# Storing the bfloat16 attention product instead of xmid, and forming xmid again during the second product

**Trace summary.** The page is one execution under the profiler, slowest core; times in us unless marked ns, Lnnn a source line. Parts: engine busy times, 40 slices in busy tenths (PEclk is TensorE's granted clock), DMA queues, the critical chain, the costliest instruction groups (busy, mean ns, idle before and its releaser), DMA issues.

```text
span 1050.0 us, 22850 instructions; the slowest of 8 cores (1042.3 to 1050.0 us)
## 1 busy us (share of the span) xinstructions
PE 976.0 (93%) x9168; PEld 864.9 (82%) x9168; DVE 462.4 (44%) x793; ACT 323.0 (31%) x932; POOL 87.2 (8%) x164
## 2 busy tenths in 40 slices
PE   2569999999999999999997889999999999999994
PEld 1458888887888888888986778888888888888884
DVE  6986666686666677765765520000000000003444
ACT  4961111111111111112755542222222222225554
POOL 0021000000000000000010002011111110010010
PEclk9659999999999999999998999999999999999997
DMA  8999999999999999998999955954433445557899
GB/s 274 326 272 254 257 249 240 245 250 251 264 252 231 229 247 260 255 260 219 305 233 288 276 106 79 166 82 81 64 64 68 67 67 81 83 86 254 296 314 335
DMA packets 40505, 216.03 MB, mean 206 GB/s; under 512 B 5184, under 2 KB 5712, under 8 KB 22736
## 3 DMA queue, kind: packets, MB, share of 16 engines
q0 software_dynamic: 21392, 82.36, 44.5%
q1 hardware_dynamic: 16704, 117.51, 33.8%
q10 hardware_dynamic: 2304, 14.69, 3.4%
HBM read 250.76 MB, written 31.46 MB: 269 GB/s over the span
## 4 chain that ended last, share of the span: by engine, by line
PE 79%; DMA 12%; DVE 3%; issue 3%; ACT 1%; DVEq 0%; SPq 0%; ACTq 0%
PE pm L327 76%; DMA stage<-mw 5%; DMA xmid<-stage 4%; DMA stage<-x 3%; DMA mo<-x 1%; PE pm L387 1%; DVE bnst L465 1%; DVE psj L489 1%; PE pt L313 1%; ACT fm L782 0%; PE pk L364 0%; PE pk L321 0%; ACT wr L853 0%; DVE fm L616 0%; DVEq L904 0%
## 5 line engine op out<-in xcount | busy, mean ns | idle before, releaser
L327 PE MATMUL pm<-wr,fm 128*128 128x256 bf16 x7936 | 890.7, 274 | 1.9 <-DVE wr L503 1.2
L327 PEld LDWEIGHTS pm<-wr,fm 128*128 128x128 bf16 x7936 | 773.7, 98 | 94.8 <-issue 3.2
L789 ACT ACTIVATE junk<-mo 128x256 bf16<-128x256 bf16 x128 | 53.3, 416 | 354.7 <-DVE mo L509 354.3
L489 DVE TENSOR_REDUCE psj<-stage 128x64 bf16<-128x2048 int32 x64 | 145.9, 2281 | 6.2 <-DMA stage<-mw 5.7
L595 DVE TENSOR_REDUCE st<-acc 128x2 f32<-128x32 f32 x8 | 1.5, 182 | 319.5 <-ACT junk L816 319.5
L810 ACT ACTIVATE mo<-pm 128x256 bf16<-128x256 f32 x128 | 49.1, 383 | 268.5 <-PE pm L387 268.5
L509 DVE SCALAR_TENSOR_TENSOR mo<-pm,mo 128x256 bf16<-128x256 f32 x128 | 53.9, 423 | 111.0 <-PE pm L327 110.9
L503 DVE TENSOR_TENSOR wr<-wr,bm 128x1024 int32<-128x1024 int32 x64 | 78.4, 1225 | 8.0 <-DMA wr<-bw 1.0
L257 POOL DMA_DIRECT2D wr<-bw x64 | 34.6, 558 | 412.2 <-PE pm L327 314.3
L782 ACT COPY fm<-pt 128x1024 bf16<-128x1024 bf16 x64 | 62.2, 1012 | 21.3 <-PE pt L313 20.7
L257 POOL DMA_DIRECT2D wr<-bu x60 | 33.8, 577 | 390.7 <-PE pm L387 317.6
(11 more groups left out here) (69 smaller groups left out, 345.4 us busy)
## 6 DMA issues: line engine op xcount, KB each, us to landing
stage<-mw SPq DMA_DIRECT2D x64, 1024.0 KB, 14.0
wr<-bw POOLq DMA_DIRECT2D x64, 512.0 KB, 26.0
wr<-bu POOLq DMA_DIRECT2D x60, 512.0 KB, 12.9
mo<-x SPq DMA_DIRECT2D x16, 1024.0 KB, 15.9
stage<-x SPq DMA_DIRECT2D x16, 1024.0 KB, 13.9
xmid<-stage ACTq DMA_DIRECT2D x14, 1024.0 KB, 15.4
fm<-xmid POOLq DMA_DIRECT2D x8, 1024.0 KB, 14.6
y<-stage SPq DMA_DIRECT2D x7, 1024.0 KB, 9.7
```

The source lines that it names most:

```text
L327: ins = e.matmul(bank[:, 0:NS], fm[:, i * 4096 + k * 128:i * 4096 + (k + 1) * 128], slot(4 * t + c)[:, u * NS:(u + 1) * NS], start=(k == 0 ...
L489: e.tensor_reduce(out=psj[:, (q % 4) * 64:(q % 4 + 1) * 64], in_=mslot(q).rearrange("p (g w) -> p g w", w=32), axis=AX.X, op=ALU.add).then ...
L789: e.activation(junk[:, :], moblk(j, i), AF.Square, accum_out=accq(j, i)).then_inc(a_q, 1)
```

**Old kernel.**

| | before |
|---|---|
| median of 3 runs | 1054.93 us (1054.84 to 1055.53) |
| profiled execution, its own time | 1051.65 us |
| its span, slowest core | 1050.0 us (cores 1042.3 to 1050.0) |
| TensorE busy (matmul) | 976.0 us, 93% |
| VectorE busy | 462.4 us, 44% |
| ScalarE busy | 323.0 us, 31% |
| memory read, written | 250.76 MB, 31.46 MB |
| chain that ended last | PE 79%, DMA 12%, DVE 3%, issue 3% |

**Computes.**

```python
def _L0_attn_ref(data, mask, weight, bias):
    bm = mask.reshape(Nb, BH, Kb, BW).sum(axis=(1, 3)) > 0          # 32x32 blocks
    w = (weight.reshape(Nb, BH, Kb, BW) * bm[:, None, :, None]).reshape(N, K)
    return einsum('bsk,nk->bsn', data, w) + bias

def _L0_ffn_ref(x, W_up, gate_w, expert_bias, lora_A, lora_B):
    top1 = argmax(x @ gate_w.T + expert_bias, axis=-1)
    base_out = einsum('bth,oh->bto', x, W_up)
    z = einsum('nh,erh->ner', x, lora_A)
    d = einsum('ner,ehr->neh', z, lora_B)
    return base_out + einsum('neh,ne->nh', d, one_hot(top1))

xmid = x + _layernorm(_L0_attn_ref(_layernorm(x), mask, weight, bias))
y = xmid + _layernorm(_L0_ffn_ref(_layernorm(xmid), ...))
```

**Patch.** The residual in `stage` is no longer stored in the middle. Instead, ScalarE stores the bfloat16 product of rows 0 to 6 from `mo`: columns of tiles 0 to 13 after block (13, i), the last two tiles after block (15, i). The squares, which overwrite the product, wait for these stores to land. The load of x into `stage` no longer waits for a store. After the middle, SyncE loads x and the product back in 28 pieces of 128 x 1,024, two in flight; VectorE forms xmid in place, and SyncE stores it. The last weight tile waits for the last of these stores and moves in the load order from behind tile 18 to behind tile 28; tile 18 no longer waits for the eleventh residual half.

```diff
...
+            def load_back(p):
+                i, u = p // 4, p % 4
+                if p >= 2:
+                    e.wait_ge(d_rs[p % 2], 16 * (p // 2))
+                e.dma_start(out=rx(p), in_=i_x[i * 128:(i + 1) * 128, u * 1024:(u + 1) * 1024]).then_inc(d_rx[p % 2], 16)
+                if u == 0:
+                    e.wait_ge(d_am[i], 16)
+                    e.wait_ge(d_at[i], 16)
+                e.dma_start(out=ra(p), in_=d_att[i * 128:(i + 1) * 128, u * 1024:(u + 1) * 1024]).then_inc(d_ra[p % 2], 16)
+
+            def store_xmid(p):
+                i, u = p // 4, p % 4
+                e.wait_ge(v_rc, p + 1)
+                e.dma_start(out=d_xmid[i * 128:(i + 1) * 128, u * 1024:(u + 1) * 1024], in_=rx(p)).then_inc(d_rs[p % 2], 16)
...
                         e.wait_ge(v_n3, 2 * (i - 2) + h + 1)
                         e.wait_ge(a_sq3, 2 * (i - 2) + h + 1)
-                        e.wait_ge(d_xm[s], 16 * (i // 2))
                     e.dma_start(out=xhalf(i, h),
...
+            e.wait_ge(v_n3, 2 * (TC - 1))
+            e.wait_ge(a_sq3, 2 * (TC - 1))
+            load_back(0)
+            load_back(1)
+            for p in range(4 * (TC - 1)):
+                store_xmid(p)
+                if p + 2 < 4 * (TC - 1):
+                    load_back(p + 2)
...
                 if t == 2 * JN - 1:
                     if c == 0:
-                        e.wait_ge(d_xm[0], 16 * 4)
-                        e.wait_ge(d_xm[1], 16 * 4)
-                        e.wait_ge(v_n3, 14)
-                        e.wait_ge(a_sq3, 14)
+                        for b in range(2):
+                            e.wait_ge(d_rs[b], 16 * 2 * (TC - 1))
...
-            for t in list(range(3, JN + 3)) + [2 * JN - 1] + list(range(JN + 3, 2 * JN - 1)):
-                if t == JN + 2:
-                    e.wait_ge(v_res, 11)
+            for t in list(range(3, 2 * JN - 3)) + [2 * JN - 1, 2 * JN - 3, 2 * JN - 2]:
...
             c2_all()
+            for p in range(4 * (TC - 1)):
+                i, u = p // 4, p % 4
+                e.wait_ge(d_rx[p % 2], 16 * (p // 2 + 1))
+                e.wait_ge(d_ra[p % 2], 16 * (p // 2 + 1))
+                e.scalar_tensor_tensor(out=rx(p), in0=ra(p), scalar=s2(R, i, 1), in1=rx(p),
+                                       op0=ALU.mult, op1=ALU.add).then_inc(v_rc, 1)
...
                 e.activation(junk[:, :], moblk(j, i), AF.Square, accum_out=accq(j, i)).then_inc(a_q, 1)
+                if j == JA - 1 and i < TC - 1:
+                    e.dma_start(out=d_att[i * 128:(i + 1) * 128, 0:JA * NS],
+                                in_=mo[:, i * 4096:i * 4096 + JA * NS]).then_inc(d_am[i], 16)
+                if j == JN - 1 and i < TC - 1:
+                    e.dma_start(out=d_att[i * 128:(i + 1) * 128, JA * NS:D],
+                                in_=mo[:, i * 4096 + JA * NS:(i + 1) * 4096]).then_inc(d_at[i], 16)
...
             def sq3(i, h):
-                n = (i % 2) * 2 + h
                 e.wait_ge(v_res, 2 * i + h + 1)
                 if i < TC - 1:
-                    e.dma_start(out=d_xmid[i * 128:(i + 1) * 128, h * HALF:(h + 1) * HALF],
-                                in_=xhalf(i, h)).then_inc(d_xm[n], 16)
+                    e.wait_ge(d_at[i] if h else d_am[i], 16)
                 e.activation(mohalf(i, h), xhalf(i, h), AF.Square,
...
```

More of the change, by code:

```diff
@@ L77, in build_program @@
     d_xmid = nc.dram_tensor("xmid", [T, D], F32, kind="Internal").ap()
+    d_att = nc.dram_tensor("att", [T, D], BF16, kind="Internal").ap()
     o_y = nc.dram_tensor("y", [T, D], F32, kind="ExternalOutput").ap()
@@ L128, in build_program @@
         d_xr = [sem("d_xr%d" % n) for n in range(4)]
-        d_xm = [sem("d_xm%d" % n) for n in range(4)]
+        d_am = [sem("d_am%d" % n) for n in range(TC - 1)]
+        d_at = [sem("d_at%d" % n) for n in range(TC - 1)]
+        d_rx = [sem("d_rx%d" % n) for n in range(2)]
+        d_ra = [sem("d_ra%d" % n) for n in range(2)]
+        d_rs = [sem("d_rs%d" % n) for n in range(2)]
+        v_rc = sem("v_rc")
         d_xf = [sem("d_xf%d" % n) for n in range(6)]
@@ L180, in build_program @@
                           fmf[:, TOK[XBUF[n] - 2] * HALF:(TOK[XBUF[n] - 2] + 1) * HALF])
+        rx = lambda p: stage[:, (p % 2) * 1024:(p % 2 + 1) * 1024]
+        ra = lambda p: stageb[:, 4096 + (p % 2) * 1024:4096 + (p % 2 + 1) * 1024]
         def part(v, n, p):
@@ L239, in sync_prog @@
                 e.wait_ge(d_y[b], 16 * sum(PARTS[n] for n in range(16) if XBUF[n] == b))
-            for s in range(4):
-                e.wait_ge(d_xm[s], 16 * (4 if s < 2 else 3))
+            for b in range(2):
+                e.wait_ge(d_rs[b], 16 * 2 * (TC - 1))
         def gpsimd_prog(e):
@@ L266, in load_xmid @@
                     e.wait_ge(t_z, TC)
-                e.wait_ge(d_xm[(i % 2) * 2 + h], 16 * (i // 2 + 1))
+                for u in range(2):
+                    e.wait_ge(d_rs[u], 16 * (2 * i + h + 1))
                 e.dma_start(out=xfin(n), in_=d_xmid[i * 128:(i + 1) * 128, h * HALF:(h + 1) * HALF]
```

**After the run.** The edit cost 6.1% of the run time.

The kernel became slower: 1118.24 us (median of 4 runs, 1116.34 to 1121.66) against 1054.88 us; ratio 1.0606, 95% interval 1.0576 to 1.0635. The profiled execution's slowest core has a span of 1117.9 us (cores 1096.4 to 1117.9); TensorE is busy for 982.5 us of it, before 976.0 of 1050.0.

The account below looks back on a forecast made before the run. It took TensorE to be held by transfers from 540 to 620 us: 15.0 us of waiting and 2 us of low clock go, less 3 and 1 us added, 13 us off. Forecast 1042 us, range 1035 to 1051 us.

Parts of the forecast that it names:

- off the path: Second product: forming xmid again costs no time as long as it ends before the last tile is wanted.
- a pair of pieces takes some 16 us, 14 pairs 225 us: Second product: forming xmid, 7 us to store and 7 to load a piece, runs from about 600 to 825 us.
- The deadline: End of the second product: the last weight tile is wanted near 905 us.
- The way to the other side: Second product: small pieces land no faster than large; last tile past 1000 us, TensorE stands some 100 us; slower 0.13.
- The gain in the middle: 540 to 620 us: nearly all 15.0 us of TensorE's waiting and 2 us of low clock go, 17 us off.
- The price of the product stores: End of first product: row 0's squares wait some 3 us for a store, traffic adds 1 us; 4 us in all.

**Why the prediction was wrong: the forming of xmid was taken as off the path.**

The forecast was 1042 us, faster; measured were 1118.24 us against 1054.88 us. The main cause is the forming of xmid in 28 pieces during the second product: with it left out and the rest of the change kept, the kernel took 1057.45 us, so it accounts for 61 of the 63 us.

**The step that failed: "a pair of pieces takes some 16 us, 14 pairs 225 us", done by 825 us.** A pair took 23 us, the forming 325 us, and it ended at 963 us; TensorE waited 58 us for weights that were queued behind it. The pair was costed as one store and one load of 7 us each and the operation, with the other piece's transfers beside them at no cost. Three things were wrong with that.

- The load of the product, 256 KB a piece, was put at nothing, and the transfers of two pieces were taken to pass beside each other. All of them go through SyncE's one queue and land in the order of their issue: a store issued at 654.0 us behind the loads of x and product of another piece landed after 20.2 us, those loads after 10.8 and 17.3 us. SyncE's wait for a store was 10.5 us on average, where 7 us were forecast. The DMA share of 0.54 in the profile before was room, but not for all that the forming adds: 28 pieces of 512 + 256 + 512 KB, 37 MB.
- SyncE runs one program in order: the load into a place waits until the store from it has landed, and the other piece's store is written behind that load. So a store was issued only when the one before had landed, SyncE stood 273 of the 325 us in these waits, and its queue was empty for 75 us. With three places for pieces in place of two it was empty for 3 us, the forming took 279 us, the wait for weights was 12.5 us and the time 1072.95 us. The single file alone would not have broken the sum: with 7 us a store and the 1.1 us between them, 28 pieces make an estimated 227 us.
- It began at 638 us, not at 600. The first two pieces were loaded by 617 us, but VectorE's program has the forming behind the gate of the last row, and SyncE waited 29.5 us for the first piece.

Of the 138 us by which the forming ended late, 38 are the later start and 100 the longer time; 46 of these went with the third place.

The Trainium skill, "DMA: Bandwidth & Descriptors", section "Anatomy of one DMA — SWDGE (gpsimd) path", gives a fit for one transfer issued by GpSimd, about 2.0 us plus bytes over 436 GB/s; for 512 KB this gives 3.2 us as an estimate. The trace has 3.2 us for the first store of xmid, issued by SyncE with nothing before it on its queue, and 9.4 us as the median of all 28, most of them behind two loads and beside the weights; the measured median is what counts here.

**The deadline was also put too late, though this did not decide.** The forecast took the time at which TensorE uses the last tile, about 905 us; with neither forming nor product stores it was 909 us. But the last tile and, behind it in GpSimd's program, tile 29 are issued only after the last store, and from that store's landing to the last chunk of tile 29 it took another 30 us. TensorE waited for tile 29 by name, and the last tile's first block came right behind it. So the forming had to end some 30 us before the use; 825 us would have met that too.

**The way to the other side was named, and given too little weight.** It said that small pieces might land no faster than large ones and the last tile come late; it was priced at 100 us and 13%. A pair took 23 us, between the 16 us of the forecast and the 29 us of that case; the reason, a piece's three transfers in line on one queue, was not in it.

**The gain in the middle was right, and under-sized.** With neither forming nor product stores the kernel took 1034.18 us: 20.6 us off, where 17 us were forecast. TensorE's waits between 540 and 620 us went, though in the changed kernel the loads of x landed no sooner (13.4 us against 13.9), and its granted clock there rose from 0.88 and 0.99 to 1.00.

**The price of the product stores was mis-sized by a factor of six.** It was put at 3 us for row 0's squares and 1 us for the traffic; it is 23 us, by the two runs without the forming (1057.45 and 1034.18 us), and so takes the whole gain of the middle. The seven stores of 896 KB fall where the DMA engines are full (share 1.00 from 440 to 480 us) and delay the last weights of the first product, for which TensorE waits 1 to 10 us, by core; and row 0's 128 KB store, behind them on ScalarE's queue, lands after 20.7 us instead of 9.7, 17.4 of them before its first packet moves, and TensorE waits 11 to 18 us for the row. With the small stores alone the kernel was 1.65% faster than before, with the large ones alone 1.06%, with both 0.27% slower. Issued by SyncE, all small stores but row 0's stood behind loads of x, and the time was 1126.65 us, no better than the 1118.24 us of the change. The Trainium skill, "DMA: Bandwidth & Descriptors", section "Issuing engines are not separate DMA queues", says that transfers of all issuing engines share the same 16 DMA engines; the time of this run agrees, in that changing the issuer alone bought nothing. Row 0's store itself did land sooner there, after 13.4 us, but a later one only after 22.3 us.

The sum: 20.6 us gained in the middle, 23.3 us lost to the product stores, 60.8 us lost to the forming, together +63.5 us; measured +63.4 us. The three are differences from one run to the next, so that they add up proves nothing; what each is due to rests on the waits that came and went with it. What stays open is how much of the 61 us an order of SyncE's program with both stores issued before the next load would give back with two places; this was not tried.

**What to carry to other kernels.**

Work moved into a stretch where the matmul engine is full is only off the path if it meets a deadline; work out its length from the issuing engine's program, wait by wait, and from all bytes that its queue must move, loads of inputs too. Two buffers whose waits stand in one in-order program never had two stores in flight here. Take the deadline from everything that is queued behind the wait, not from the one transfer that has it. And a short transfer that something waits for should not follow long ones on the same queue: look at what was issued there before; here stores issued up to 40 us earlier were still ahead.

**What the runs showed of the hardware.**

- A 128 KB store landed in 2 to 3 us when little else was under way, in 9.7 us at a busy time with its queue empty, in 13.4 us with stores of 896 KB under way on another queue, and in 20.7 us behind such stores on its own queue, where its first packet moved 17.4 us after its issue.
- Three transfers issued within 1.2 us on SyncE's queue (512, 256 and 512 KB) landed after 10.8, 17.3 and 20.2 us, in the order of issue, beside weight loads; at 916 us, with no weights under way, after 5.3, 5.6 and 6.3 us.
- With a DMA share of 0.97 in the second product the engines moved 205 GB/s (three pieces in flight), where at 1.00 in the middle of the kernel before they moved 282 GB/s: the share of busy time does not say how many bytes are left to be had.
- After a stop of some 50 us TensorE's granted clock was 0.50 in the records of 940 to 980 us, its lower level (1.2 GHz); the first whole block of 32 matmuls after it took 4.8 us instead of 3.5 us.
